# Second layer of a graph network: source rows turned one group ahead and scored three groups behind, and the update's input rows added on TensorE

## The chip, the cores and the metric

The kernel runs on one core of one Trainium2 chip. The metric is the device time of one execution in microseconds (us); lower is better. A run of a kernel is compared as the median of its executions.

## The reference

Four graph layers are applied in turn to 50,000 nodes with 128 features, over 25,000 edges sorted by their destination. Each has a residual and a layer norm. The change touches the second layer alone:

```python
h_src = (x @ W_src).reshape(N, H, D)
h_dst = (x @ W_dst).reshape(N, H, D)
h_src_e = h_src[src]
e = jax.nn.leaky_relu(h_src_e + h_dst[dst], 0.2)
s = jnp.einsum('ehd,hd->eh', e, attn)
...
alpha = exp / (denom[dst] + 1e-08)
out = jax.ops.segment_sum((h_src_e * alpha[..., None]).reshape(-1, H * D), dst, num_segments=N)
out = out @ W_out + b_out
out = out + x
...
out = (out - mu) * jax.lax.rsqrt(var + LN_EPS) * gamma + beta
```

The layer's result is added to `x` once more and normed a second time, as every layer's is.

## The kernel before

Edges stand in 25,088 slots: 128 partitions of `J` = 196, worked in 49 groups of `ET` = 4 slots, a group being 128 x 4 rows of 128 float32. A row that is computed from a destination stands in the last slot of that destination's edges. Layers run one after the other, and within the second layer there are three stages, each of which ends before the next begins:

1. **The gather stage.** For every group, GpSimd (POOL) gathers the four source rows with four indirect DMAs into one of four places (`hbuf`, line 1749), and SP loads the destination rows (`load_raw`, line 2084). VectorE (DVE) spreads each destination's row over its edges (`spread_rows`, one multiplication at L849 and four dependent additions at L853). TensorE (PE) turns the eight tiles (`project`, L1430 and L1432, into PSUM banks 0 to 3), ScalarE (ACT) copies them to SBUF (`project` of ACT, L1112), PE multiplies them with `W_src` and `W_dst` (L1408: `h_src` into bank 4 or 5, the sum into bank 6 or 7), ACT keeps `h_src` in `H` (L1112) and 0.2 times the sum in `bufb` (L1129), and DVE makes the score (`score1`: the maximum of `bufb` and the bank at L865, times `attn` at L867, summed per head at L868).
2. **The softmax and the sums over edges**, which nothing here changes.
3. **The update stage.** DVE divides and finishes the sums (`aggregate`, L691 and L697, into `bufc`), PE turns them (`turn_agg`, L1479), ACT copies them (`turn_agg` of ACT, L1112), PE multiplies with `W_out` on top of the bias (`times_wout`, L1408, in bank 2), DVE adds the input rows and takes their mean and variance (`y1`: the addition at L728, then L585 and L588), POOL makes the inverse root (`root`, L1809 to L1816) and `x + beta` (`x_beta`, L1852), ACT scales (`y_scaled`, L1150), DVE multiplies with `gamma`, adds and takes the second statistics (`z1`, L738, L741, L585, L588), POOL makes the second root, ACT scales again (`out1`, L1159), PE turns the result (`turn_out`, L1497), ACT copies it, PE multiplies for the third layer (`to_rows`, L1408, banks 3 and 4), and ACT copies those out (`keep_rows`). SP loads the input rows and stores both results.

Every engine runs its own list in order, and the order is written by hand: `skewed(engine, [(part, lag), ...])` emits, for step s, each part for group s - lag in the order of the list, with the first and last steps written out and the middle in a loop. Semaphores hold an engine in `hold` until the other is done. These are the lists that the change touches:

```python
skewed(dve, [(spread_rows(1), 0), (score1, 1)])
groups(act, project)
skewed(pe, [(project, 0)], 4)
skewed(dve, {0: [(aggregate, 0), (out0, 1)],
             1: [(y1, 1), (aggregate, 0), (z1, 2)]}[k])
skewed(act, [(keep_turned, 5), (turn_agg, 0), (y_scaled, 1), (out1, 3), (keep_rows, 6)])
skewed(pe, [(turn_agg, 0), (turn_out, 4), (times_wout, 0), (to_rows, 5)])
```

In the gather stage PE also waits before its products until the score of two groups back has read the bank, and POOL gathers group g once PE has turned group g - 4. In the update, `times_wout` of a group waits until `y1` of the group before it is done with bank 2.

Of the kernel before, what the change touches and what calls it, by code (L numbers as in the profile page):

```python
# [16 lines left out]
ALU = mybir.AluOpType  # L17
# [68 lines left out]
def hold(eng, sem, value):  # L86

    if isinstance(sem, From):
        sem, value = sem.sem, value + sem.base
    eng.wait_ge(sem, value)  # L90
    if not isinstance(value, int):
        eng.nop(nofuse=True)

# [50 lines left out]
def build(nc, x, src, dst, ew, ea, w0t, w_attn, bias0, w_src, w_dst, attn, w_out, b_out, gamma, beta,  # L144
          w2, a_src, a_dst, b2, b2t, w31, b31, w32, b32, out):
    ctx = ExitStack()
    with ctx:
# [180 lines left out]
        PS = [ctx.enter_context(nc.psum_tensor(f"ps{i}", [P, 512], fp32)) for i in range(8)]  # L328

# [136 lines left out]
        def _(dve):  # L466
# [213 lines left out]
            def slot_update(k):  # L680
# [4 lines left out]
                def aggregate(g, b, r, first):  # L685
                    c = Chain(dve, s_agg[k])
                    c.start(g, AGG[k])
                    hold(dve, s_cl[k][b], r * CLD[k] + CLD[k])
# [33 lines left out]
                def y1(g, b, r, first):  # L722
                    c = Chain(dve, s_y[1])
                    c.start(g, 1 + 2 * ET)
                    hold(dve, s_wm, g + 1)
                    if not first:
                        hold(dve, s_z, g * Z1 - Z1)
                    c.inc(v.tensor_tensor(quad(bufd, b), PS[2][:, :].rearrange("p (j f) -> p j f", f=D),  # L728
                                          bufa[:, b, 0:ET, :], ALU.add))
                    stats(c, lambda i: bufd[:, b * ET + i, :], ET, 0, b)  # L730
                    c.finish()

                def z1(g, b, r, first):
# [5 lines left out]
                    if not first:  # L739
# [7 lines left out]
                             1: [(y1, 1), (aggregate, 0), (z1, 2)]}[k])  # L747
# [113 lines left out]
            def score1(g, b, r, first):  # L861
# [3 lines left out]
                c.link(v.tensor_tensor(bufb[:, b, 0:ET, :], bufb[:, b, 0:ET, :],  # L865
                                       PS[6 + b][:, :].rearrange("p (j f) -> p j f", f=D), ALU.max))
                c.link(v.tensor_tensor(bufb[:, b, 0:ET, :], bufb[:, b, 0:ET, :], bc(attn_bc[:], ET), ALU.mult))  # L867
                c.inc(v.tensor_reduce(S[:, :, bass.ds(back(g) * ET, ET)].rearrange("p h j -> p j h"),  # L868
                                      bufb[:, b, 0:ET, :].rearrange("p j (h f) -> p j h f", f=HD), AX.X, ALU.add))
                c.finish()  # L870

            skewed(dve, [(spread_rows(1), 0), (score1, 1)])
# [235 lines left out]
        def _(act):  # L1108
# [10 lines left out]
            def project(g, b, r, first):  # L1119
# [4 lines left out]
                move(bufT[:, b, ET:2 * ET, :], PS[2 + b][:, :].rearrange("p (j f) -> p j f", f=P), s_ev[1])  # L1124
                hold(act, s_mm[1], g + 1)
                move(H[:, bass.ds(back(g) * ET, ET), 0:D], PS[4 + b][:, :].rearrange("p (j f) -> p j f", f=D), s_he[1])
                if not first:
                    hold(act, s_sv[1], g * 3 - 3)
                a.activation(bufb[:, b, 0:ET, :], PS[6 + b][:, :].rearrange("p (j f) -> p j f", f=D),  # L1129
                             ACT.Copy, scale=0.2).then_inc(s_he[1], 1)  # L1130
# [6 lines left out]
            def slot_update(k):  # L1137
# [132 lines left out]
            groups(act, project)  # L1270
# [133 lines left out]
        def _(pe):  # L1404
# [20 lines left out]
            def project(g, slot, r, first):  # L1425
                b = slot % 2
                hold(pe, s_ga[1][slot], r * 64 + 64)
                hold(pe, s_sp[1], g * (ET + 1) + ET)
                for i in range(ET):
# [42 lines left out]
            def slot_update(k):  # L1472
# [9 lines left out]
                def times_wout(g, b, r, first):  # L1482
                    hold(pe, s_we, g + 1)
                    if not (isinstance(g, int) and g == 0):
                        hold(pe, s_y[1], g * (1 + 2 * ET))
                    mm(PS[2][:, :], ones3[:], b3[:, 3, 0:D].unsqueeze(1).broadcast_to([P, ET, D]), stop=False)
                    for i in range(ET):
                        o = PS[2][:, i * D:(i + 1) * D]
# [114 lines left out]
            skewed(pe, [(project, 0)], 4)  # L1603
# [119 lines left out]
        def _(pool):  # L1723
# [129 lines left out]
            skewed(pool, [(root(s_y[1], 1 + 2 * ET, s_rc[1], 0, ET, True), 1),  # L1853
# [359 lines left out]
```

## Time and profile before

| what | us |
|---|---|
| median of 3 runs | 4994.23 (4981.73 to 5011.25) |
| the profiled execution's own time | 4977.78 |
| its span from first to last instruction | 4976.0 |
| PE, DVE, ACT, POOL busy in the span | 2489.9, 3259.0, 2060.8, 3507.5 |
| gather stage of the second layer, from DVE's first to its last instruction | 1839.38 to 2188.26 |
| update stage, from DVE's first `aggregate` to PE's last `to_rows` | 2313.87 to 2781.24 |

Times in rows are us from the span's start. A row of a timeline gives start, length, engine, line, operation, output and input, the count of merged instructions, and in brackets how long the engine had been idle and what ended that. PEclk is the clock that TensorE was granted, as a share of 2.4 GHz; it has two levels, 2.4 and 1.2 GHz, so that a stretch's PEclk tells what share of it ran at either.

### The profile page before, as it was taken

The numbers are of one execution on the slowest core, as the hardware profiler recorded it, in microseconds if no ns is written. First come the engines' busy times: TensorE is split into PE (matmuls) and PEld (weight loads), VectorE is DVE, ScalarE is ACT, GpSimd is POOL, SyncE is SP. The second block draws the span as 40 slices with busy tenths as digits, with TensorE's granted clock in tenths as the row PEclk, the third lists the DMA queues.
The fourth block names the chain that finished last, engine by engine and source line by source line (L and its number), as shares of the span: only waits on it lengthen the run. The fifth ranks groups of instructions, "written<-read, shape, count | busy, mean of one in ns | idle before, by whom it ended". The sixth has DMA issues, their size and how long they took to land. (4 is left out here: it accounts for less than half of the span.)

```text
span 4976.0 us, 66063 instructions
## 1 busy us (share of the span) xinstructions
PE 2489.9 (50%) x14393; PEld 2005.0 (40%) x14393; DVE 3259.0 (65%) x11863; ACT 2060.8 (41%) x5047; POOL 3507.5 (70%) x3621
## 2 busy tenths in 40 slices
PE   2888888888600016631666444451000038988900
PEld 1777777677500016631555343441000025555500
DVE  5888888888668865578666576775444445445444
ACT  2777777777500002321555443452222222223266
POOL 5888888888487776621555676776777777777754
PEclk9999999999855558875666666765555569999955
DMA  2455555555332222210222476564333334444466
GB/s 85 167 181 185 190 191 192 192 191 186 143 100 66 82 79 78 75 37 16 86 89 83 153 227 190 178 197 138 110 120 109 111 87 87 83 82 89 74 207 209
DMA packets 342922, 640.12 MB, mean 129 GB/s; under 512 B 62657, under 2 KB 173870, under 8 KB 342700
## 3 DMA queue, kind: packets, MB, share of 16 engines
q1 hardware_dynamic: 244384, 498.82, 29.4%
q0 software_dynamic: 91296, 113.23, 11.1%
q10 hardware_dynamic: 7020, 25.60, 1.3%
q8 instruction: 79, 1.29, 0.1%
q14 instruction: 143, 1.17, 0.1%
HBM read 292.56 MB, written 348.92 MB: 129 GB/s over the span
## 5 line engine op out<-in xcount | busy, mean ns | idle before, releaser
L1112 ACT ACTIVATE work<-ps 128x512 f32<-128x512 f32 (+4 forms) x968 | 485.1, 536 | 690.2 <-PE ps L1408 232.9
L1861 POOL DMA_INDIRECT work<-t,gsrc x588 | 625.3, 1063 | 181.2 <-issue 167.3
L1749 POOL DMA_INDIRECT work<-t,gsrc x392 | 404.0, 1031 | 172.4 <-issue 109.3
L1952 POOL DMA_INDIRECT acc<-work,idx_add x196 | 310.4, 1583 | 132.5 <-ACT work L1112 78.6
L1777 POOL TENSOR_TENSOR rs<-rs,half 128x8 f32<-128x8 f32 x196 | 365.8, 1866 | 16.3
L1408 PE MATMUL ps<-wext,H 128*128 128x130 f32 x2352 | 370.4, 299 | 0.0
L1408 PEld LDWEIGHTS ps<-wext,H 128*128 128x128 f32 x2352 | 359.4, 214 | 24.6 <-issue 17.9
L904 DVE TENSOR_TENSOR S<-work,S 128x7 f32<-128x7 f32 x84 | 14.0, 167 | 467.6 <-DMA work<-t,gsrc 467.6
L1637 PE MATMUL ps<-ident,colv 128*1 128x128 f32 x3 | 1.1, 373 | 614.4 <-DVE colv L996 614.4
L1896 POOL DMA_INDIRECT acc<-work,dscat x196 | 255.5, 1304 | 70.4 <-issue 70.4
L1284 ACT ACTIVATE work<-work,B 128x128 f32<-128x128 f32 x588 | 190.2, 391 | 266.7 <-DVE work L948 263.8
L1408 PE MATMUL ps<-H,wext 128*128 128x512 f32 x588 | 280.0, 599 | 9.6 <-ACT H L1112 9.6
L1766 POOL DMA_INDIRECT slot_of_node<-slot_i,dscat x196 | 230.3, 1175 | 62.5 <-issue 62.5
L1243 ACT ACTIVATE work<-ps 128x390 f32<-128x390 f32 (+1 forms) x441 | 182.2, 467 | 216.6 <-DMA t<-work 206.3
L1749 POOL DMA_INDIRECT work<-in_x,src_i x196 | 223.3, 1139 | 64.1 <-issue 64.1
L1408 PE MATMUL ps<-wext,work 128*128 128x130 f32 x1180 | 266.5, 384 | 1.3 <-ACT work L1112 1.3
L1749 POOL DMA_INDIRECT gsrc<-slot_of_node,src_i x196 | 217.6, 1110 | 64.5 <-issue 63.0
L1408 PEld LDWEIGHTS ps<-wext,work 128*128 128x128 f32 x1180 | 250.0, 287 | 27.3 <-ACT work L1112 19.8
L1637 PEld LDWEIGHTS ps<-ident,colv 128*1 128x1 f32 x3 | 0.2, 79 | 614.9 <-DVE colv L996 614.9
L1749 POOL DMA_INDIRECT work<-in_x,dstc x196 | 209.8, 1070 | 53.3 <-issue 53.3
L757 DVE BATCH_NORM_STATS2 st<-H 128x6 f32<-128x128 f32 x1176 | 241.8, 279 | 5.0
L1618 PE MATMUL ps<-ident,H 128*128 128x128 f32 x392 | 95.1, 417 | 282.7 <-DVE H L978 282.7
(336 smaller groups left out, 8704.2 us busy)
## 6 DMA issues: line engine op xcount, KB each, us to landing
t<-work SPq DMA_DIRECT2D x144, 520.0 KB
t<-H SPq DMA_DIRECT2D x96, 512.0 KB, 4.0
work<-t SPq DMA_DIRECT2D x84, 455.0 KB, 5.3
work<-t SPq DMA_DIRECT2D x147, 256.0 KB, 2.9
sums_now<-work SPq DMA_DIRECT2D x84, 448.0 KB, 2.8
t<-work SPq DMA_DIRECT2D x56, 455.0 KB, 3.2
H<-in_x SPq DMA_DIRECT2D x48, 512.0 KB
acc<-H SPq DMA_DIRECT2D x48, 512.0 KB, 5.0
```

The source lines that it names most:

```text
L757: last = v.bn_stats(st[:, which, i, :], src_of(i))
L1112: a.activation(to, of, ACT.Copy).then_inc(sem_, 1)
L1243: a.activation(drow[:, n % 4, 3 * k:3 * k + w, :], PS[2 + k][:, 0:w * EXT].rearrange("p (j e) -> p j e", e=EXT), ACT.Copy, scale=2.0).then ...
L1284: last = a.activation(gate[:, b, r, :], gate[:, b, r, :], ACT.Tanh, scale=l_inv[:, lo + r:lo + r + 1])
L1408: return t.matmul(to, w, m, start=start, stop=stop)
L1618: last = t.transpose(PS[q][:, (r - i) * P:(r - i + 1) * P], H[:, lo + r, 0:D], ident[:])
L1749: q.indirect_dma_start(out=to, out_offset=None, in_=table, in_offset=bass.IndirectOffsetOnAxis(ap=rows_, axis=0)).then_inc(sem_, 16)
L1766: q.indirect_dma_start(out=slot_of_node[:, :], out_offset=bass.IndirectOffsetOnAxis(ap=dscat[:, j:j + 1], axis=0), in_=slot_i[:, j:j + 1], ...
L1777: c.inc(q.tensor_tensor(root_of, root_of, half[:], ALU.pow))
L1861: q.indirect_dma_start(out=got[:, n % 3, i, :], out_offset=None, in_=t2[k - 2][:, :], in_offset=bass.IndirectOffsetOnAxis(ap=gsrc[:, lo + ...
L1896: q.indirect_dma_start(out=acc[:, :], out_offset=bass.IndirectOffsetOnAxis(ap=dscat[:, lo + i:lo + i + 1], axis=0), in_=x3o[:, b, i, :], i ...
L1952: q.indirect_dma_start(out=acc[:, :], out_offset=bass.IndirectOffsetOnAxis(ap=idx_add[:, g % 2, i:i + 1], axis=0), in_=bufb[:, g % 2, i, : ...
```

## The change

In the gather stage, PE's `project` becomes `turn_rows`, which runs a group ahead, and `project` with the products alone; ACT's becomes `keep_turned_rows` and `keep_products`, the latter one step later; the sum is kept unscaled in one of four places of `bufb`, so that PE's bank is free once ACT has copied it, and `score1` runs three groups behind and takes the maximum of 0.2 times the sum and the sum from that copy. In the update, the input rows go into the bank of `times_wout` as one more product with the identity, banks 2 and 5 take turns, DVE's addition goes away, the first statistics and ACT's `y_scaled` read the bank, and `aggregate` stands first in DVE's list. The wait for the load of the input rows moves from DVE to PE, and SP's next load waits for `times_wout` in place of `y1`.

```diff
-                    hold(dve, s_cl[k][b], r * CLD[k] + CLD[k])
+                    if k == 0:
+                        hold(dve, s_cl[k][b], r * CLD[k] + CLD[k])
...
                 def y1(g, b, r, first):
-                    c.start(g, 1 + 2 * ET)
+                    c.start(g, 2 * ET)
                     hold(dve, s_wm, g + 1)
-                    if not first:
-                        hold(dve, s_z, g * Z1 - Z1)
-                    c.inc(v.tensor_tensor(quad(bufd, b), PS[2][:, :].rearrange("p (j f) -> p j f", f=D),
-                                          bufa[:, b, 0:ET, :], ALU.add))
-                    stats(c, lambda i: bufd[:, b * ET + i, :], ET, 0, b)
+                    stats(c, lambda i: PS[2 + 3 * b][:, i * D:(i + 1) * D], ET, 0, b)
...
-                             1: [(y1, 1), (aggregate, 0), (z1, 2)]}[k])
+                             1: [(aggregate, 0), (y1, 1), (z1, 2)]}[k])
...
-                c.link(v.tensor_tensor(bufb[:, b, 0:ET, :], bufb[:, b, 0:ET, :],
-                                       PS[6 + b][:, :].rearrange("p (j f) -> p j f", f=D), ALU.max))
-                c.link(v.tensor_tensor(bufb[:, b, 0:ET, :], bufb[:, b, 0:ET, :], bc(attn_bc[:], ET), ALU.mult))
+                e = edge_sums(b)
+                c.link(v.scalar_tensor_tensor(e, e, 0.2, e, ALU.mult, ALU.max))
+                c.link(v.tensor_tensor(e, e, bc(attn_bc[:], ET), ALU.mult))
...
-            skewed(dve, [(spread_rows(1), 0), (score1, 1)])
+            skewed(dve, [(by_two(spread_rows(1)), 0), (score1, 3)], 4)
...
+            def keep_products(g, slot, r, first):
+                b = slot % 2
                 hold(act, s_mm[1], g + 1)
                 move(H[:, bass.ds(back(g) * ET, ET), 0:D], PS[4 + b][:, :].rearrange("p (j f) -> p j f", f=D), s_he[1])
                 if not first:
-                    hold(act, s_sv[1], g * 3 - 3)
-                a.activation(bufb[:, b, 0:ET, :], PS[6 + b][:, :].rearrange("p (j f) -> p j f", f=D),
-                             ACT.Copy, scale=0.2).then_inc(s_he[1], 1)
+                    hold(act, s_sv[1], g * 3 - 9)
+                move(edge_sums(slot), PS[6 + b][:, :].rearrange("p (j f) -> p j f", f=D), s_he[1])
...
                     hold(act, s_rc[1], g * 4 + 4)
+                    if not first:
+                        hold(act, s_z, g * Z1 - Z1)
...
-                        y = bufd[:, b * ET + i, :]
-                        last = a.activation(y, y, ACT.Identity, scale=rs[:, 0, b, i:i + 1], bias=nmr[:, b, i:i + 1])
+                        last = a.activation(bufd[:, b * ET + i, :], PS[2 + 3 * b][:, i * D:(i + 1) * D], ACT.Identity, scale=rs[:, 0, b, i:i + 1], bias=nmr[:, b, i:i + 1])
...
-            groups(act, project)
+            skewed(act, [(by_two(keep_turned_rows), 0), (keep_products, 1)], 4)
...
-            def project(g, slot, r, first):
+            def turn_rows(g, slot, r, first):
...
+            def project(g, slot, r, first):
+                b = slot % 2
                 hold(pe, s_ev[1], g * 2 + 2)
                 if not (isinstance(g, int) and g < 2):
                     hold(pe, s_he[1], (g - 1) * 2)
-                    hold(pe, s_sv[1], g * 3 - 5)
...
                 def times_wout(g, b, r, first):
                     hold(pe, s_we, g + 1)
-                    if not (isinstance(g, int) and g == 0):
-                        hold(pe, s_y[1], g * (1 + 2 * ET))
-                    mm(PS[2][:, :], ones3[:], b3[:, 3, 0:D].unsqueeze(1).broadcast_to([P, ET, D]), stop=False)
+                    hold(pe, s_cl[1][b], r * CLD[1] + CLD[1])
+                    if not first:
+                        hold(pe, s_ys, g - 1)
+                    bank = PS[2 + 3 * b]
+                    mm(bank[:, :], ones3[:], b3[:, 3, 0:D].unsqueeze(1).broadcast_to([P, ET, D]), stop=False)
+                    mm(bank[:, :], ident[:], bufa[:, b, 0:ET, :], start=False, stop=False)
...
-            skewed(pe, [(project, 0)], 4)
+            skewed(pe, [(turn_rows, 0), (project, 1)], 4)
...
-                            hold(sp, s_y[1], (g - 1) * (1 + 2 * ET))
+                            hold(sp, s_wm, g - 1)
```

PE's list at the start of the gather stage, groups 0 and 1, before (a row is line, operation, output and input with bank numbers; banks 0 to 3 take turned rows, 4 and 6 the products of an even group):

```order
L1430 MATMUL ps0<-ident,work 128x128 x4
L1432 MATMUL ps2<-ident,work 128x128 x4
L1408 MATMUL ps4<-wsrc,work 128x128
L1408 MATMUL ps6<-wsrc,work 128x128
L1408 MATMUL ps6<-wdst,work 128x128
```

and in the change:

```order
L1442 MATMUL ps0<-ident,work 128x128 x4
L1444 MATMUL ps2<-ident,work 128x128 x4
L1442 MATMUL ps1<-ident,work 128x128 x4
L1444 MATMUL ps3<-ident,work 128x128 x4
L1418 MATMUL ps4<-wsrc,work 128x128
L1418 MATMUL ps6<-wsrc,work 128x128
L1418 MATMUL ps6<-wdst,work 128x128
```

The turns of group 1 now stand ahead of the products of group 0, and so on for every pair of groups.

DVE's list in the same place, from the spreading of group 1 on, before (L849 and L853 spread, L865 to L868 score):

```order
L849 TENSOR_TENSOR work<-work,endm 128x4x128
L853 SCALAR_TENSOR_TENSOR work<-work,cont 128x128 x4
L865 TENSOR_TENSOR work<-work,ps6 128x512
L867 TENSOR_TENSOR work<-work,attn_bc 128x512
L868 TENSOR_REDUCE S<-work 128x4x8
```

and in the change, from the spreading of group 3 on, the first that a score follows:

```order
L856 TENSOR_TENSOR work<-work,endm 128x4x128
L860 SCALAR_TENSOR_TENSOR work<-work,cont 128x128 x4
L873 SCALAR_TENSOR_TENSOR work<-work 128x512
L874 TENSOR_TENSOR work<-work,attn_bc 128x512
L875 TENSOR_REDUCE S<-work 128x4x8
```

The score's first operation reads SBUF alone, and it is that of group 0, no longer of the group before the one just spread.

DVE's list in the update, one step, before (L728 to L588 is `y1`, L691 and L697 `aggregate`, the rest `z1`):

```order
L728 TENSOR_TENSOR work<-ps2,work 128x512
L585 BN_STATS st<-work 128x6 x4
L588 BN_AGGR mvs<-st 128x2 x4
L691 SCALAR_TENSOR_TENSOR H<-Cf,firstm,H 128x128 x4
L697 TENSOR_TENSOR work<-H,B 128x512
L738 TENSOR_TENSOR work<-work,gam_bc 128x512
L741 TENSOR_TENSOR work<-work 128x512
```

and in the change:

```order
L702 SCALAR_TENSOR_TENSOR H<-Cf,firstm,H 128x128 x4
L708 TENSOR_TENSOR work<-H,B 128x512
L595 BN_STATS st<-ps5 128x6 x4
L598 BN_AGGR mvs<-st 128x2 x4
L745 TENSOR_TENSOR work<-work,gam_bc 128x512
L748 TENSOR_TENSOR work<-work 128x512
```

The addition is gone, `aggregate` stands ahead of the first statistics, and these read a bank.

## Rows read from the trace of the kernel before

**Rows 1.** Busy time by stretch: gather stage, update stage, dense DVE stretch of layer one.

```profile
core 0: us, PE busy (x) PEld busy (x) DVE busy (x) ACT busy (x) POOL busy (x), PEclk, DMA share, GB/s
1839.38:2188.26 348.88, 222.72 (x1568) 208.22 (x1568) 201.57 (x391) 105.67 (x197) 208.79 (x196) 0.88 0.27 74
...
2313.87:2781.24 467.37, 294.63 (x1323) 247.94 (x1323) 310.05 (x1176) 240.91 (x684) 254.53 (x440) 0.61 0.24 81
1500.00:1800.00 300.00, 0.00 (x0) 0.00 (x0) 262.89 (x906) 13.37 (x45) 229.73 (x207) 0.50 0.25 77
```

**Rows 2.** Waits in the gather stage: us in total, times, longest.

```profile
DVE work L865 <- ACT work L1129: 90.7, 47, 11.3
...
POOL work L1749 <- PE ps L1432: 61.0, 37, 3.3
```

**Rows 3.** Groups by line, gather stage, POOL: busy, mean ns, idle before.

```profile
L1749 POOL DMA_INDIRECT work<-t,gsrc x196 | 208.6, 1064 | 112.7 <-PE ps L1432 61.0 <-issue 49.9 <-DMA work<-t,gsrc 1.7
```

**Rows 4.** Timeline of DVE in the gather stage.

```profile
2006.46 0.69 DVE L865 TENSOR_TENSOR work<-work,ps 128x512 f32<-128x512 f32 x1 [1.79 <-ACT work L1129]
...
2008.99 0.69 DVE L849 TENSOR_TENSOR work<-work,endm 128x512 f32<-128x512 f32 x1 [0.18 <-issue]
...
2012.25 0.69 DVE L865 TENSOR_TENSOR work<-work,ps 128x512 f32<-128x512 f32 x1 [0.26 <-ACT work L1129]
```

**Rows 5.** Timeline of POOL in the gather stage.

```profile
2006.22 0.94 POOL L1749 DMA_INDIRECT work<-t,gsrc  x1 [0.45 <-PE ps L1432]
...
2009.07 1.42 POOL L1749 DMA_INDIRECT work<-t,gsrc  x1 [0.30 <-issue]
```

**Rows 6.** Timeline of PE in the gather stage at 1.2 GHz.

```profile
2168.29 1.19 PE L1408 MATMUL ps<-wsrc,work 128*128 128x128 f32 x4 [1.75 <-DVE S L868]
...
2173.11 0.63 PE L1408 MATMUL ps<-wdst,work 128*128 128x128 f32 x2
```

**Rows 7.** One line of the update, L728: durations, first and last start.

```profile
L728 DVE TENSOR_TENSOR work<-ps,work x49: 691/692/693, 2320.0 to 2751.4; 128x512 f32<-128x512 f32 x49
```

**Rows 8.** Timeline of DVE in the update.

```profile
2543.50 0.69 DVE L728 TENSOR_TENSOR work<-ps,work 128x512 f32<-128x512 f32 x1 [1.94 <-PE ps L1408]
...
2550.48 0.38 DVE L588 BATCH_NORM_AGGREGATE mvs<-st 128x2 f32<-128x6 f32 x4
2552.86 0.69 DVE L728 TENSOR_TENSOR work<-ps,work 128x512 f32<-128x512 f32 x1 [2.00 <-PE ps L1408]
```

**Rows 9.** Timeline of ACT in the update.

```profile
2549.36 0.60 ACT L1112 ACTIVATE work<-ps 128x512 f32<-128x512 f32 x1 [2.75 <-PE ps L1479]
...
2553.46 0.22 ACT L1112 ACTIVATE sdt<-ps 128x6 f32 x2
```

**Rows 10.** Timeline of PE in the update at 1.2 GHz.

```profile
2550.30 0.59 PE L1408 MATMUL ps<-b,ones 128*128 128x512 bf16 x1 [0.24 <-issue]
2550.68 1.91 PE L1408 MATMUL ps<-wout,work 128*128 128x128 f32 x8
2553.82 0.48 PE L1408 MATMUL ps<-b,ones 128*128 128x390 bf16 x1 [1.23 <-ACT sdt L1112]
...
2555.51 0.74 PE L1408 MATMUL ps<-wext,work 128*128 128x130 f32 x2
2557.38 1.09 PE L1479 MATMUL ps<-ident,work 128*128 128x128 f32 x4 [1.12 <-DVE work L697]
```

**Rows 11.** Timeline of PE in the update at 2.4 GHz.

```profile
2736.29 0.33 PE L1408 MATMUL ps<-b,ones 128*128 128x390 bf16 x1 [1.65 <-ACT sdt L1112]
...
2737.18 0.44 PE L1408 MATMUL ps<-wext,work 128*128 128x130 f32 x2
2739.43 0.63 PE L1479 MATMUL ps<-ident,work 128*128 128x128 f32 x4 [1.81 <-DVE work L697]
```

**Rows 12.** Timeline of PE in layer one: four float32 products of 512 columns.

```profile
723.15 1.88 PE L1408 MATMUL ps<-H,wext 128*128 128x512 f32 x4
```

**Rows 13.** DMA issues by line: count, KB each, median us to landing.

```profile
work<-t SPq DMA_DIRECT2D x147, 256.0 KB, 2.9
```

More of the change, by code:

```diff
@@ L92, in hold, with by_two, body @@
         eng.nop(nofuse=True)
+def by_two(part):
+    def body(g, slot, r, first):
+        part(g, slot % 2, r * 2 + slot // 2, isinstance(g, int) and g < 2)
+    return body
 def back(g):
@@ L328, in build, with edge_sums @@
         PS = [ctx.enter_context(nc.psum_tensor(f"ps{i}", [P, 512], fp32)) for i in range(8)]
+        def edge_sums(n):
+            return bufb[:, n // 2, n % 2 * ET:(n % 2 + 1) * ET, :]
         def bc(ap, n):
@@ L864, in score1 @@
                 hold(dve, s_he[1], g * 2 + 2)
-                c.link(v.tensor_tensor(bufb[:, b, 0:ET, :], bufb[:, b, 0:ET, :],
-                                       PS[6 + b][:, :].rearrange("p (j f) -> p j f", f=D), ALU.max))
-                c.link(v.tensor_tensor(bufb[:, b, 0:ET, :], bufb[:, b, 0:ET, :], bc(attn_bc[:], ET), ALU.mult))
+                e = edge_sums(b)
+                c.link(v.scalar_tensor_tensor(e, e, 0.2, e, ALU.mult, ALU.max))
+                c.link(v.tensor_tensor(e, e, bc(attn_bc[:], ET), ALU.mult))
                 c.inc(v.tensor_reduce(S[:, :, bass.ds(back(g) * ET, ET)].rearrange("p h j -> p j h"),
-                                      bufb[:, b, 0:ET, :].rearrange("p j (h f) -> p j h f", f=HD), AX.X, ALU.add))
+                                      e.rearrange("p j (h f) -> p j h f", f=HD), AX.X, ALU.add))
                 c.finish()
-            skewed(dve, [(spread_rows(1), 0), (score1, 1)])
+            skewed(dve, [(by_two(spread_rows(1)), 0), (score1, 3)], 4)
             scan_messages(1, softmax(1))
@@ L1116, in _, with keep_turned_rows @@
             a.activation(lew[:], lew[:], ACT.Ln, bias=one[:, 0:1]).then_inc(s_aset, 1)
-            def project(g, b, r, first):
+            def keep_turned_rows(g, b, r, first):
                 hold(act, s_tr[1], g + 1)
@@ L1428, in project @@
                 hold(pe, s_sp[1], g * (ET + 1) + ET)
+                if not (isinstance(g, int) and g < 2):
+                    hold(pe, s_ev[1], (g - 1) * 2)
                 for i in range(ET):
@@ L1483, in times_wout @@
                     hold(pe, s_we, g + 1)
-                    if not (isinstance(g, int) and g == 0):
-                        hold(pe, s_y[1], g * (1 + 2 * ET))
-                    mm(PS[2][:, :], ones3[:], b3[:, 3, 0:D].unsqueeze(1).broadcast_to([P, ET, D]), stop=False)
+                    hold(pe, s_cl[1][b], r * CLD[1] + CLD[1])
[4 more added lines that the diff above has]
+                    mm(bank[:, :], ident[:], bufa[:, b, 0:ET, :], start=False, stop=False)
                     for i in range(ET):
-                        o = PS[2][:, i * D:(i + 1) * D]
+                        o = bank[:, i * D:(i + 1) * D]
                         last = mm(o, bufT[:, 0, i, :], wout[:], start=False, stop=i == ET - 1)
@@ L1852, in x_beta @@
                 q.tensor_tensor(bufa[:, b, ET:2 * ET, :], bufa[:, b, 0:ET, :], bc(bet_bc[:], ET), ALU.add).then_inc(s_xb, 1)
-            skewed(pool, [(root(s_y[1], 1 + 2 * ET, s_rc[1], 0, ET, True), 1),
+            skewed(pool, [(root(s_y[1], 2 * ET, s_rc[1], 0, ET, True), 1),
                           (root(s_z, Z1, s_rc2, 1, ET, True, True, 0.25), 2), (x_beta, 0)])
```

## Prediction

> **What bounds the kernel now.** I first read the busy times by stretch, for the two stages that the change touches [rows 1]. The gather stage takes 348.9 us for 49 groups, 7.12 each; PE, DVE and POOL are busy 64%, 58% and 60% of it, so none of them fills it, and PE's clock reads 0.88 (24% of the time at 1.2 GHz). The update takes 467.4 us; PE is busy 63%, DVE 66%, and the clock reads 0.61 (78% of the time at 1.2 GHz). The stretch of 125.6 us between them (2188.26 to 2313.87) is not touched, and each stage ends before the next begins, so what a stage loses the kernel loses.
>
> Then the waits of the gather stage [rows 2]: DVE's score stood 90.7 us, in 47 of 49 groups, until ACT had kept the sum of the group just spread; POOL stood 61.0 us until PE had turned the rows four groups back. The timeline of DVE shows the form: the wait was 1.79 before one score and 0.26 before the next [rows 4].
>
> For the update I read one line's first and last start: L728 runs every 8.99 us ((2751.4 - 2320.0) / 48) [rows 7], which leaves 467.4 - 48 x 8.99 = 36 us for the first group and the drain. In a step of DVE from 2543.50 to 2552.86, 9.36 us, 2.00 are a wait for PE's product with `W_out`, at the end of the step [rows 8]: sums, PE's turns, ACT's copy, PE's product, DVE's addition are one chain around four engines.
>
> I take half a per cent, 25 us, as what a measurement of this kernel can tell from no change.
>
> **The gather stage, part by part.** Score three groups behind: the product for a score is now issued two DVE steps before it. The chain that has to fit is turns, products and copies. At 1.2 GHz the products take 5.45 (2168.29 to 2173.74) [rows 6] and eight turns 2 x 1.09, the update's four of the same shape being 1.09 [rows 10]; with ACT's two copies of 0.60 each and handovers that is about 9.4, against two steps of 5.8. So the wait should go, and it is covered even at the lower level. What is late next: DVE alone, and POOL alone.
>
> - DVE: 348.9 - 90.7 = 258.2; giving back the shortest wait seen, 0.26, 47 times, 270.4, which is 5.52 per group. The maximum becomes a scalar-tensor-tensor of the same shape; L865 and L849, one with an operand in a bank and one without, both take 0.69 [rows 4], so I charge nothing. The four places cost no instruction.
> - POOL: 208.6 busy and 112.7 idle less the 61.0 for PE [rows 3], 260.3; with 0.45, the short wait seen [rows 5], given back 37 times, 277, or 5.65 per group. But a gather took 0.94 beside L865 and 1.42 beside L849 [rows 4, 5], and DVE will stand less. Lower bound 5.65 (now); upper bound four gathers of 1.42 + 0.30, 6.88. The nearest row for POOL beside a DVE that hardly rests is the stretch in layer one where DVE is 88% busy: 207 indirect DMAs in 300 us [rows 1], 1.45 each, 5.80 per four. I take 5.8 and POOL as the stage's bound.
> - ACT's list: the copy of the turned rows of a group now stands ahead of the products' of the group before; ACT is 30% busy (105.67 of 348.88) [rows 1], so this costs nothing, and if it were on the path it would be 1.2 a group.
> - PE: turns a group ahead wait for a spread row and a gather, and the products queue behind them; these have the two steps of slack above. SP's loads of the destination rows are unchanged (2.9 to landing [rows 13], issued one DVE step ahead).
>
> Sum: 49 x 5.8 = 284, and 12 at the end: the last gather's landing (2.9, as for the loads), two sets of products at 2.4 GHz (half of 5.45 each), ACT's two copies (1.2) and a score (three times 0.69 with gaps, 2.4). 296, **53 us less**. From both sides: 49 x 5.52 + 12 = 282 (66 less) to 49 x 6.88 + 12 = 349 (nothing).
>
> **The update, part by part.** DVE's addition goes: 0.69 [rows 8]. With `aggregate` first, PE's turns and product of a group have the whole rest of the DVE step and the next `aggregate` to finish in. DVE alone then needs 9.36 - 2.00 - 0.69 = 6.67 per group. Statistics and ACT's scaling read a bank in place of SBUF; by the equal 0.69 above I charge nothing, with 0.1 a group, 5 us, to either side.
>
> A loop of ACT and PE comes close to that. In ACT's list a group's copy of turned sums is followed by `y_scaled`, `out1` and `keep_rows`: 2549.36 to 2553.68, 4.32 [rows 9]. PE's `to_rows` waits for the last of them (0.14 later), and PE's next turns stand behind it. At 1.2 GHz that is 4.32 + 0.14 + 2.43 (2553.82 to 2556.25) + 1.09 + 0.14 = 8.12 [rows 10]; at 2.4 GHz 4.32 + 0.14 + 1.33 (2736.29 to 2737.62) + 0.63 + 0.14 = 6.56 [rows 11].
>
> PE alone gains a float32 product of 512 columns with the identity. Four instructions of that shape, two for each product, took 1.88 in layer one [rows 12], so 0.94 for one at 2.4 GHz and 1.88 at 1.2. PE's step at 1.2 GHz: two sets of turns 2.18, bias and `W_out` 2.29 (2550.30 to 2552.59), identity 1.88, `to_rows` 2.43, together 8.8 [rows 10]; at 2.4 GHz 1.26 + 1.15 + 0.94 + 1.33 = 4.7.
>
> So at 2.4 GHz DVE (6.67) and the loop (6.56) nearly tie; two chains of equal length that meet three times a step do not run free of waits, and I add three handovers of 0.14: 7.1. At 1.2 GHz PE is the bound, 8.8 and one handover, 8.9. Which level? PE would be busy nearly all of a step at 1.2 GHz, and 4.7 of 7.1, 66%, at 2.4 GHz. The gather stage with PE busy 64% reads 0.88, the update with 63% reads 0.61 [rows 1]; the update's PE stands in short pieces at 1.2 GHz and most of that standing goes. I take the gather's 0.88: 0.76 / 7.1 + 0.24 / 8.9 groups per us, 7.46 per group. 48 x 7.46 + 36 = 394, **73 us less**. From both sides: 48 x 6.67 + 36 = 356 (111 less) to 48 x 8.9 + 36 = 463 (4 less).
>
> The small parts: `times_wout` now waits for the load and for `y_scaled` two groups back, with `to_rows` and the next turns queued behind; the load is issued a step ahead (2.9 [rows 13]) and `y_scaled` of that group stands earlier in ACT's own list than the copy that PE waits for anyway. SP's load is released by the product in place of the statistics, earlier; two stores queue behind it, due two groups later. POOL's work, 254.5 in 467.4 [rows 1], is 5.2 a group and stays beside DVE's 6.67.
>
> **Sum.** 53 + 73 = 126 off the profiled execution's own time of 4977.8: 4852. That execution is 16 us under the median of the runs shown, so I add half of it: **4860 us**.
>
> **The rivals.**
> - *PE's clock in the update stays where it is* (15%). For it: 0.61 with PE as busy as in the gather stage. Against: PE's standing shrinks. Price: 0.22 / 7.1 + 0.78 / 8.9 gives 8.43 a group, 441, 27 less; with the gather's 53, 4906.
> - *POOL takes back the gather stage* (11%). For it: 1.42 beside an operation of DVE on SBUF, and the score's first operation now is one. Against: 0.94 was still seen in the same step. At the worst row the stage stays at 349 and the kernel ends at 4913.
> - The Trainium skill, "SBUF — State Buffer", section "SBUF: two separate sides", names such a mechanism: DVE and GpSimd share a port pair that is an exclusive lock, and a DVE operation with two SBUF inputs holds it against a GpSimd operation that reads SBUF, for the whole instruction. By that rule the score's first operation, which had one input in a bank, becomes a further holder, and the time would move toward this rival's 4913. The trace agrees as far as one gather goes: 0.94 beside L865, 1.42 beside L849 [rows 4, 5].
> - *Both stages run at their floors* (10%): 66 + 111 less, 4809. For it, both floors are of work that the rows show; against, engines that tie rarely do.
> - *Slower* (4%): the added product and waits keep PE the bound at 1.2 GHz in both stages. PE's 7.63 a group in the gather (5.45 + 2.18) makes 49 x 7.63 + 12 = 386, 37 more; the update at 8.9 and three more handovers, 9.3, 482, 15 more: 5038 with the 8. It decides once the gather stage's clock falls under 0.61, where a mixture of 5.8 and 7.63 reaches today's 7.12. Against: 0.88 now, with PE standing more than it will.
> - That the change doesn't do what it says, the score still waiting for its own group, is excluded by the lists: the product stands two DVE steps ahead.
>
> **How the numbers follow.** My case, 60%, spans 4825 to 4895: the gather between 45 and 65 less, the update between 45 and 90. The range of 4805 to 4920 adds the two dearer rivals and most of the floors; outside lie the slower case, the end of the floors case and tails, under 2 in 10. Faster by over 25 us: all but the slower rival and a little, 0.94; within: 0.03; slower: 0.03.
>
> **What would show it.** In the gather stage: no wait of the score for ACT beyond 0.3, the wait of POOL for PE down to about 0.45 a time, gathers of 1.1 to 1.2 in the mean, 296 us. In the update: L728's operation gone, DVE's wait before its first statistics under 0.5, the stretch's PEclk near 0.9, 394 us. I am wrong if the clock stays at 0.61 there, if gathers near 1.4 make POOL's step over 6.4, or if a new wait as long as the old one stands before the second statistics, where DVE needs ACT's `y_scaled`.

## The result, and the profile after

The changed kernel takes 4834.11 us (median of 4 runs, 4829.92 to 4849.56) beside 4995.18 for the kernel before: ratio 0.9673, 95% interval 0.9646 to 0.9700. The profiled execution took 4829.92 (span 4828.2) beside 4977.78, 147.9 less; the prediction's sum had 126 less. Busy time by stretch, kernel after, gather stage and update (columns as in [rows 1]):

```profile
core 0: us, PE busy (x) PEld busy (x) DVE busy (x) ACT busy (x) POOL busy (x), PEclk, DMA share, GB/s
1841.42:2121.28 279.86, 197.43 (x1568) 189.49 (x1568) 200.86 (x391) 107.24 (x197) 210.61 (x196) 0.93 0.33 92
2246.91:2623.16 376.25, 249.74 (x1421) 187.78 (x1421) 277.76 (x1127) 233.65 (x684) 264.01 (x440) 0.90 0.30 101
```

The gather stage went from 348.9 to 279.9, 69 less; the update from 467.4 to 376.3, 91 less. The stretch between them stayed at 125.6. The stages lost 160, the span 148: the part ahead of the gather stage is 2 longer, the part behind the update 10 (2205.0 in place of 2194.8). Nothing of either was edited. The profiled execution of before is 17 under its median (4977.78 beside 4995.18), and in the fourteen profiles of this study the part behind the update lies between 2194.8, before's own, and 2229.1; so I put the 12 down to scatter. The medians are 161 apart, as the stages are.

Waits in the gather stage, kernel after (total, times, longest):

```profile
ACT work L1119 <- PE ps L1444: 97.2, 42, 25.2
...
POOL work L1766 <- issue: 59.1, 194, 0.3
PE ps L1442 <- DVE work L860: 32.2, 19, 2.1
...
DVE work L873 <- ACT work L1119: 14.2, 12, 3.3
```

L873 is the first operation of the score, L1766 the gathers. The 90.7 us of the score and the 61.0 of POOL [rows 2] are 14.2 and nothing; of the 14.2, 10 are four waits in the first and last groups of the stage (2.55, 3.05, 1.21 and 3.28). Groups by line of POOL in that stretch, after:

```profile
L1766 POOL DMA_INDIRECT work<-t,gsrc x195 | 209.6, 1075 | 59.4 <-issue 59.1 <-DMA work<-t,gsrc 0.3
```

Beside [rows 3] a gather is as long as it was (1075 ns, 1064 before) and POOL stands only for its own issue, 0.30 a time: 269.0 us without a break. DVE hardly stands either. Its timeline, after:

```profile
1994.45 0.69 DVE L856 TENSOR_TENSOR work<-work,endm 128x512 f32<-128x512 f32 x1 [0.18 <-issue]
...
1997.62 0.69 DVE L873 SCALAR_TENSOR_TENSOR work<-work 128x512 f32<-128x512 f32 x1 [0.27 <-DVE work L860]
1998.42 0.69 DVE L874 TENSOR_TENSOR work<-work,attn_bc 128x512 f32<-128x512 f32 x1
1999.33 0.69 DVE L875 TENSOR_REDUCE S<-work 128x512 f32 x1 [0.22 <-DVE work L874]
1999.94 0.68 DVE L856 TENSOR_TENSOR work<-work,endm 128x512 f32<-128x512 f32 x1
```

From one L856 to the next it is 5.49, with no wait for another engine (the wait of 1.79 in [rows 4] is gone); over the whole stage the 49 starts of L856 lie 5.50 apart in the mean. Two engines run through at the same pace.

Waits in the update, after, up to 2617, ahead of the last copies (L1418 are PE's products, L1119 ACT's copies, L1160 `y_scaled`, L1833 the end of POOL's root, L595 the first statistics):

```profile
PE ps L1418 <- ACT sdt L1119: 84.9, 46, 4.6
...
ACT work L1160 <- POOL nmr L1833: 45.4, 27, 3.7
DVE st L595 <- PE ps L1418: 32.6, 24, 4.2
```

The same wait of DVE for the product with `W_out`, before:

```profile
DVE work L728 <- PE ps L1408: 92.1, 49, 4.3
```

It fell from 92.1 us in 49 steps to 32.6 in 24; the addition of [rows 8] is gone. What PE waits for now is ACT's last copy of an output group (84.9). The step is read from one line, as in [rows 7]; first the line of after, then part of DVE's timeline:

```profile
L745 DVE TENSOR_TENSOR work<-work,gam_bc x49: 654/659/1441, 2259.9 to 2599.8; 128x512 f32<-128x512 f32 x49
```

```profile
2451.18 0.66 DVE L745 TENSOR_TENSOR work<-work,gam_bc 128x512 f32<-128x512 f32 x1
...
2457.82 0.66 DVE L745 TENSOR_TENSOR work<-work,gam_bc 128x512 f32<-128x512 f32 x1
...
2464.73 0.89 DVE L595 BATCH_NORM_STATS2 st<-ps 128x6 f32<-128x128 f32 x4 [1.68 <-PE ps L1418]
```

(2599.8 - 2259.9) / 48 is 7.08 a group, 8.99 before. The step from 2451.18 is 6.64, and the next, with the wait of 1.68, is 8.2. From 2300 on most steps alternate between 6.64 and about 7.25 with PEclk at 1.00; the step of 8.2 is one of eight, between 2341 and 2540, that take 8.2 to 8.7 with PEclk at 0.79 or 0.80.

### The profile page after: what moved, and what is told of

The parts are those of the page before. It is cut to its first block and busy times, and to the rows that moved or that the text cites. A ratio compares the mean times of both kernels' runs of the same rounds, so it can differ in the third digit from the quotient of the medians.

```text
span 4828.2 us, 65933 instructions
## 1 busy us (share of the span) xinstructions
PE 2434.2 (50%) x14491; PEld 1940.3 (40%) x14491; DVE 3225.0 (67%) x11814; ACT 2055.9 (43%) x5047; POOL 3534.9 (73%) x3621
## 5 line engine op out<-in xcount | busy, mean ns | idle before, releaser
L1878 POOL DMA_INDIRECT work<-t,gsrc x588 | 641.5, 1091 | 181.2 <-issue 170.7
L1119 ACT ACTIVATE work<-ps 128x512 f32<-128x512 f32 (+4 forms) x1017 | 511.3, 540 | 610.4 <-PE ps L1418 214.0
L1766 POOL DMA_INDIRECT work<-t,gsrc x392 | 405.8, 1035 | 119.5 <-issue 119.2
L1418 PE MATMUL ps<-wext,H 128*128 128x130 f32 x2352 | 378.2, 303 | 0.0
L1418 PEld LDWEIGHTS ps<-wext,H 128*128 128x128 f32 x2352 | 366.4, 218 | 25.1 <-issue 17.6
L1913 POOL DMA_INDIRECT acc<-work,dscat x196 | 253.6, 1294 | 70.3 <-issue 70.3
L1418 PE MATMUL ps<-H,wext 128*128 128x512 f32 x588 | 279.8, 598 | 9.6 <-ACT H L1119 9.6
L1766 POOL DMA_INDIRECT work<-in_x,src_i x196 | 225.8, 1152 | 64.0 <-issue 64.0
L1766 POOL DMA_INDIRECT gsrc<-slot_of_node,src_i x196 | 217.4, 1109 | 64.5 <-issue 63.1
L1766 POOL DMA_INDIRECT work<-in_x,dstc x196 | 212.8, 1086 | 53.4 <-issue 53.4
L1418 PE MATMUL ps<-wext,work 128*128 128x130 f32 x1180 | 248.3, 365 | 1.4 <-ACT work L1119 1.4
L1287 ACT ACTIVATE F<-F 128x21 f32<-128x21 f32 x84 | 18.7, 222 | 530.0 <-DVE F L922 530.0
L1442 PE MATMUL ps<-ident,work 128*128 128x128 f32 x196 | 31.8, 286 | 420.2 <-DMA work<-t,gsrc 374.5
```

The source lines that it names most:

```text
L1119: a.activation(to, of, ACT.Copy).then_inc(sem_, 1)
L1418: return t.matmul(to, w, m, start=start, stop=stop)
L1766: q.indirect_dma_start(out=to, out_offset=None, in_=table, in_offset=bass.IndirectOffsetOnAxis(ap=rows_, axis=0)).then_inc(sem_, 16)
L1878: q.indirect_dma_start(out=got[:, n % 3, i, :], out_offset=None, in_=t2[k - 2][:, :], in_offset=bass.IndirectOffsetOnAxis(ap=gsrc[:, lo + ...
L1913: q.indirect_dma_start(out=acc[:, :], out_offset=bass.IndirectOffsetOnAxis(ap=dscat[:, lo + i:lo + i + 1], axis=0), in_=x3o[:, b, i, :], i ...
```

## Experiments

Each kernel was compared with the kernel before on its chip. Where stages are compared they run as above: from the first spread to the scan, and from the first sum to the last copy of the output rows.

**1 and 2. Each stage's edits alone.** The diff of `gather_part` is `by_two`, `edge_sums`, `score1`, the two `keep_` parts, `turn_rows` and their lists; that of `update_part` is the rest.

> The gather stage's edits alone (the update as before). My theory: the two stages stand one after the other and share nothing but the stretch between, so this kernel has the changed kernel's gather stage (280 us in place of 349) and the update of before (467): about 69 us less than before, ratio 0.986. Rival: the clock or the transfers of one stage reach into the other, so the gather stage here is not 280, or the update not 467, by more than 8 us.

> The update's edits alone (the gather stage as before). My theory: gather stage 349, update 376 in place of 467: about 91 us less than before, ratio 0.982; with the run of the gather stage's edits alone the two savings add up to that of the whole change within 10 us. Rival, as above: one of the stages comes out more than 8 us from these.

`gather_part`: 4932.57, ratio 0.9878 (0.9843 to 0.9913); `update_part`: 4905.55, ratio 0.9811 (0.9775 to 0.9847). Windows, first of `gather_part`, then of `update_part` (gather stage and update in each):

```profile
1840.62:2121.12 280.50, 195.29 (x1568) 187.13 (x1568) 200.82 (x392) 107.56 (x197) 211.25 (x196) 0.94 0.33 92
2246.73:2712.65 465.92, 297.25 (x1323) 249.79 (x1323) 309.98 (x1176) 241.13 (x684) 252.10 (x440) 0.59 0.24 82
```

```profile
1841.70:2191.41 349.71, 223.30 (x1568) 208.77 (x1568) 201.34 (x392) 105.57 (x197) 208.05 (x196) 0.88 0.26 74
2316.97:2692.46 375.49, 249.65 (x1421) 188.15 (x1421) 275.14 (x1127) 233.45 (x684) 262.09 (x440) 0.90 0.30 101
```

All four stages are within 2 us of the expected ones: the stages are separate, and so are their clocks.

**3 and 4. Which part of the gather stage's edit.** `turns_not_ahead` has, on PE and ACT,

```diff
-skewed(act, [(by_two(keep_turned_rows), 0), (keep_products, 1)], 4)
+skewed(act, [(by_two(keep_turned_rows), 0), (keep_products, 0)], 4)
-skewed(pe, [(turn_rows, 0), (project, 1)], 4)
+skewed(pe, [(turn_rows, 0), (project, 0)], 4)
```

and `lag_two` only `(score1, 2)` in place of `(score1, 3)`.

> The changed kernel, but PE turns a group's rows and projects them in the same step, and ACT keeps both in the same step; the score stays three groups behind. Theory A (the score's lag alone removed the wait): PE's step at 2.4 GHz is 1.23 of turns, about 1.4 for ACT's two copies and 2.5 of products, near 5.2, still under DVE's 5.49, and the lag hides the rest: gather stage 280 to 300 us. Theory B (turning one group ahead is what took the wait away): PE stands for ACT's copies in each step, the clock falls, and the gather stage goes back to 330 us or more, PE's wait for ACT being the largest of the stage.

> The changed kernel with the score two groups behind in place of three. Theory A: the products of the scored group stand on PE right behind the turns of the group spread last, so between that spread and the score one DVE step of 5.49 must hold turns, products and ACT's copies: 1.23 + 2.5 + 1.2, about 5, at 2.4 GHz, but 2.18 + 5.45 + 1.2, 8.8, at 1.2 GHz. So the wait of the score for ACT comes back in the steps at the lower clock: 20 to 60 us more in the gather stage. Rival: the wait was only the one group of lag too few, and two are as good as three: gather stage 280 within 5 us.

`turns_not_ahead`: 4828.95, ratio 0.9650 (0.9614 to 0.9685), gather stage 280.5. `lag_two`: 4888.78, ratio 0.9777 (0.9742 to 0.9813), gather stage 330.2. Windows of the gather stage, first of `turns_not_ahead`, then of `lag_two`, and waits of `lag_two`:

```profile
1837.93:2118.42 280.49, 192.46 (x1568) 180.71 (x1568) 201.08 (x391) 103.20 (x197) 210.62 (x196) 0.97 0.32 92
```

```profile
1833.67:2163.92 330.25, 241.51 (x1568) 236.73 (x1568) 200.69 (x391) 105.45 (x197) 206.25 (x196) 0.76 0.28 78
```

```profile
DVE work L873 <- ACT work L1119: 71.2, 26, 7.6
...
POOL work L1766 <- PE ps L1444: 42.0, 26, 3.0
```

Theory A held in both. Turning ahead is worth nothing beside a lag of three: without it PE stands 78 us for ACT's copies, but the stage is as long (280.5). The wait of `turns_not_ahead`:

```profile
PE ps L1418 <- ACT work L1119: 78.2, 49, 1.7
```

The third group of lag is worth 50 of the 69 us. With two, the score's wait for ACT is back, with it POOL's for PE, and the clock reads 0.76 in place of 0.93. The copy of the sum into four places, with PE's bank free as soon as ACT has copied it, was not undone alone, as the lag needs it; so its share is not known.

**5 to 7. Which engine bounds the gather stage now, and what lengthens a gather.** `stt_gather`:

```diff
-v.tensor_tensor(raw, raw, ends, ALU.mult)
+v.scalar_tensor_tensor(raw, raw, 1.0, ends, ALU.mult, ALU.mult)
-v.tensor_tensor(e, e, bc(attn_bc[:], ET), ALU.mult)
+v.scalar_tensor_tensor(e, e, 1.0, bc(attn_bc[:], ET), ALU.mult, ALU.mult)
```

`weave` issues the spread and the score as two generators that take turns, and waits for an operation only ahead of the next of its own chain; `weave_stt` has both edits:

```diff
-skewed(dve, [(by_two(spread_rows(1)), 0), (score1, 3)], 4)
+in_turn(spread1(t_ * 4 + q, q % 2, t_ * 2 + q // 2, False),
+        score1(t_ * 4 + (q - LAG), u, t_ + (q - LAG - u) // 4, False))
```

> The changed kernel; in the gather stage the two elementwise products of DVE that were tensor-tensor (by the row ends, by the attention weights) become scalar-tensor-tensor with a factor of 1.0, so that no tensor-tensor operation with two operands in SBUF is left there. Theory F (the form lengthens the gathers): in the changed kernel gathers of 1.17 to 1.43 stand beside L856 and L874 and gathers of 0.94 beside the scalar-tensor-tensor operations L860 and L873, so all gathers fall to 0.94 to 0.96, mean 1.075 before. Rival R (two operands in SBUF lengthen them, whatever the form, or it is the size of the operation): mean 1.07 or more. On the time, under F: if POOL alone bounds the changed stage, POOL's step falls from 5.48 to 4.98 and the stage from 280 to about 256; if DVE's own list bounds it (5.49), it stays at 280 within 3.

> The changed kernel; on DVE the operations of the spread and of the score three groups back are issued in turn (ends, leak, slot 3, attention, slot 2, sum, slot 1, slot 0), so that each waits less for the one before it in its own chain: six of the eight gaps of about 0.2 go, 1.0 of the step of 5.49. Theory D (DVE's list alone bounds the changed stage): the stage falls by 25 us or more, to 255 or less, until POOL's own step shows. Theory P (POOL's four gathers, 5.48 with what DVE lengthens, are a second bound of the same height): 275 to 280, and DVE now waits for PE's turns or for ACT.

> Both of the last two edits together. Under F and P together neither edit alone moves the time and both do: POOL's step is 4 x (0.95 + 0.30) = 5.0, DVE's about 4.5, so the stage is 49 x 5.0 + 12 = 257, about 23 us less than the changed kernel (ratio to before about 0.963). Under D alone it is no shorter than the woven list alone. If PE or ACT shows next (PE needs 7.6 in a step at 1.2 GHz), it stays over 265 and the clock of the stage falls under 0.9.

`stt_gather`: 4846.19, ratio 0.9690 (0.9646 to 0.9735), gather stage 279.4, gathers 1069 ns. Theory F fell. DVE and POOL side by side, timelines of `stt_gather` (there L876 is the score's first operation, L877 its product with `attn`, L858 the product of the spread):

```profile
1995.61 0.69 DVE L876 SCALAR_TENSOR_TENSOR work<-work 128x512 f32<-128x512 f32 x1 [0.27 <-DVE work L863]
1996.41 0.69 DVE L877 SCALAR_TENSOR_TENSOR work<-work,attn_bc 128x512 f32<-128x512 f32 x1
...
1998.14 0.69 DVE L858 SCALAR_TENSOR_TENSOR work<-work,endm 128x512 f32<-128x512 f32 x1 [0.17 <-issue]
```

```profile
1995.38 0.94 POOL L1769 DMA_INDIRECT work<-t,gsrc  x1 [0.30 <-issue]
1996.62 1.30 POOL L1769 DMA_INDIRECT work<-t,gsrc  x1 [0.30 <-issue]
1998.23 1.42 POOL L1769 DMA_INDIRECT work<-t,gsrc  x1 [0.30 <-issue]
```

The gather beside L876, which reads one tensor twice, takes 0.94; those beside L877 and L858, of the same form now and of the same length, take 1.30 and 1.42. But the first starts 0.23 ahead of L876, while the other two start inside L877 and L858. In an earlier step of the same run a gather starts inside L876, and takes as long:

```profile
1892.92 0.69 DVE L876 SCALAR_TENSOR_TENSOR work<-work 128x512 f32<-128x512 f32 x1 [0.27 <-DVE work L863]
```

```profile
1892.98 1.45 POOL L1769 DMA_INDIRECT work<-t,gsrc  x1 [0.30 <-issue]
```

The whole trace says the same. In `stt_gather` 84 gathers start while one of these three operations has more than 0.13 us left (40 in L858, 39 in L877, 5 in L876), and every one ends 0.81 to 0.83 after that operation does. The five of before that start inside L865, which has one operand in a bank, take 0.94 to 0.95, and so do the seven of `stt_gather` inside L878, a reduction of one tensor. So what lengthens a gather is to start inside an operation of DVE with two operands in SBUF, whatever its form and also where both are the same tensor. The other way round nothing is held up: L876 takes 0.69 with a gather under way.

`weave`: 4829.02, ratio 0.9669 (0.9633 to 0.9705), gather stage 273.7. `weave_stt`: 4823.18, ratio 0.9672 (0.9620 to 0.9724), 273.9, where theory F had promised 257. Of `weave`, POOL's line and two waits:

```profile
L1810 POOL DMA_INDIRECT work<-t,gsrc x195 | 203.3, 1043 | 59.4 <-issue 59.1 <-DMA work<-t,gsrc 0.3
```

```profile
PE ps L1486 <- DMA work<-t,gsrc: 391.4, 28, 347.4
...
DVE work L897 <- ACT work L1163: 48.1, 37, 4.5
```

DVE's list is shorter by its gaps, and DVE stands again, at the end of a chain that begins with PE waiting for a gather (28 times; 347.4 is the time ahead of the stage). POOL still does not stand: 203.3 + 59.4 of the 273.7, a step of 4 x (1.043 + 0.30) = 5.37 beside DVE's 5.49 in the changed kernel. So theory P held, though its 275 to 280 was a little high: POOL is a bound of its own, 2% under DVE's list. Part of POOL's step is itself standing for DVE, as the gathers that start inside DVE's operations are the longer ones: 195 x (1.075 - 0.944) = 26 us in the changed kernel, by the 0.944 of the gathers that start clear of them.

**8. The same form in the update.** `stt_update` makes L745 and L748 scalar-tensor-tensor with a factor of 1.0.

> The changed kernel; in the update DVE's product by gamma and its addition of the input term (L745, L748) become scalar-tensor-tensor with a factor of 1.0. Under F, POOL's operations beside them are no longer lengthened: L1829 falls from 1.21 to under 1.10, L1826 from 0.50 to under 0.35, and ACT's wait for POOL's root from 45 to under 25 us. If that wait is on the path the update falls by 10 us or more from 376; if DVE's list and PE's product bound it, it stays within 5. Rival R: no duration moves.

4829.44, ratio 0.9672 (0.9632 to 0.9713), update 374.8; L1829 takes 1210 ns (1208 in the changed kernel), L1826 496 as there. Rival R held.

**9 to 11. The three parts of the update, each undone.** `y1_first` changes one list:

```diff
-1: [(aggregate, 0), (y1, 1), (z1, 2)]
+1: [(y1, 1), (aggregate, 0), (z1, 2)]
```

`add_on_dve` drops the product with the identity and adds on DVE (with the waits of before for bank and load, `y_scaled` in place):

```diff
-mm(bank[:, :], ident[:], bufa[:, b, 0:ET, :], start=False, stop=False)
+c.inc(v.tensor_tensor(quad(bufd, b), PS[2 + 3 * b][:, :]..., bufa[:, b, 0:ET, :], ALU.add))
```

`one_bank` uses bank 2 for every group, so that the product waits one scaling more:

```diff
-hold(pe, s_ys, g - 1)
+hold(pe, s_ys, g)
```

> The changed kernel, but DVE's list in the update has the statistics of a group ahead of the next group's sums again. Theory O (the order carries the update's gain): between the sums and the statistics only one second part of 2.6 us is left for PE's turns 0.6, ACT's copy 0.6, PE's two products 2.2 and the handovers, 3.8 at 2.4 GHz and about 6.5 at 1.2 GHz, so DVE waits 1.2 to 4 in each step: update 376 to 430 or more, clock under 0.8. Rival: the gain is DVE's addition and the second bank; the order is worth under 10 us.

> The changed kernel, but the input rows are added by DVE again (reading the bank, writing SBUF, from which statistics and ACT's scaling read), and PE's product with the identity is gone; the order and the two banks stay. Theory D (DVE's list is the bound in most steps of the changed update): a step of DVE grows by 0.69 and a gap of 0.1, from 6.64 and 7.2 to 7.4 or more: update 376 to 391 to 400. Rival P (PE is what the steps over 6.64 wait for): PE sheds 1.0 at 2.4 GHz, and the update stays within 5 of 376.

> The changed kernel with one bank for the product in place of two: PE's product of a group waits until ACT has scaled the group before. The chain of one group is then statistics 1.3, POOL's root 1.9 to 2.4, ACT's scaling 1.5, PE's products 2.2, and handovers of 0.6: 7.5 to 8 at 2.4 GHz with nothing else in the way, so 8 to 9 a step: update 376 to 420 to 470. Rival: ACT's scaling is early enough that the second bank is worth under 10 us.

`y1_first`: 4944.45, ratio 0.9873 (0.9821 to 0.9925). `add_on_dve`: 4856.11, ratio 0.9716 (0.9683 to 0.9750). `one_bank`: 4984.40, ratio 0.9982 (0.9959 to 1.0006). Windows of the update in that order, then a wait of `y1_first` and two of `one_bank`:

```profile
2245.05:2733.53 488.48, 317.64 (x1421) 238.05 (x1421) 276.30 (x1127) 235.10 (x684) 248.68 (x440) 0.74 0.23 78
```

```profile
2244.96:2634.86 389.90, 229.39 (x1323) 190.01 (x1323) 305.26 (x1176) 242.00 (x684) 262.90 (x440) 0.83 0.29 98
```

```profile
2247.78:2766.15 518.37, 335.87 (x1421) 256.14 (x1421) 277.15 (x1127) 235.51 (x684) 264.23 (x440) 0.69 0.21 73
```

```profile
DVE st L595 <- PE ps L1418: 154.2, 49, 5.9
```

```profile
DVE st L595 <- PE ps L1418: 175.8, 49, 6.0
PE ps L1418 <- ACT work L1160: 150.2, 48, 5.5
```

Beside 376: the order undone costs 112, the second bank 142 (more than the 44 to 94 expected), DVE's addition 14. They don't add up, since order and bank each open the same chain: with either one undone, DVE waits for PE in all 49 steps, and the stage is longer than before the change (467). That PE's added product, which now stands in that chain, makes it longer is likely, but was not tried apart. The addition is a matter of DVE's list: 0.3 more in the step of 7.08 ((2611.6 - 2257.1) / 48 = 7.39 by the line of its product with `gamma`).

**12. A version that takes less than both.** `weave` and, in ACT's list of the update,

```diff
-[(keep_turned, 5), (turn_agg, 0), (y_scaled, 1), (out1, 3), (keep_rows, 6)]
+[(keep_turned, 5), (turn_agg, 0), (keep_rows, 6), (y_scaled, 1), (out1, 3)]
```

> The woven list of the gather stage (274 us seen) and, in the update, ACT's copies of the output rows taken ahead of its two scalings in its list. In the changed update PE stands 85 us for the last of these copies before it may write the rows' banks again, and its next turns and product stand behind. Theory L (this loop through ACT is what makes every other step 7.2 in place of 6.64): PE's wait falls under 30 us, DVE's wait for PE's product from 33 to under 15, and the update from 376 to 350 to 362: in all 4805 beside 4828 for the changed kernel. Rival: DVE's steps stay as they are since POOL's root or the lower clock makes them: update 370 or more.

4806.70 (4 runs, 4791.18 to 4829.23), ratio 0.9638 (0.9593 to 0.9684). That interval overlaps the changed kernel's; the stages tell more. Windows, and waits in the update:

```profile
1841.15:2112.75 271.60, 195.70 (x1568) 187.92 (x1568) 184.50 (x391) 107.34 (x197) 202.35 (x196) 0.93 0.34 95
2238.32:2585.64 347.32, 254.09 (x1421) 188.87 (x1421) 284.38 (x1127) 231.19 (x684) 263.55 (x440) 0.88 0.32 110
```

```profile
ACT work L1204 <- POOL nmr L1877: 69.5, 29, 3.6
...
DVE st L595 <- PE ps L1462: 4.5, 4, 3.8
...
PE ps L1462 <- ACT sdt L1163: 1.5, 1, 1.5
```

Theory L held: 29 off the update (375.3 in `weave` alone), 20 of them in the steps and 9 at the end, PE's wait for the copies from 84.9 to 1.5, DVE's for PE from 32.6 to 4.5. The stage even ends under the prediction's floor of 356, whose 36 for the first group and the drain are 27 here. ACT now waits longer for POOL's root (69.5 beside 45.4), without harm, as the copies PE needs no longer stand behind that wait.

## Why the prediction was right or wrong

The direction, the two stages that give it and, in the main, their mechanisms came as forecast; both sizes were too small, by 16 us in the gather stage and 18 in the update, and the untouched parts of the two profiles took 12 of it back.

- **Gather stage, 296 forecast, 279.9 measured.** That the score's wait goes with the lag was right (`lag_two`, `turns_not_ahead`), and that DVE and POOL are what is late next (`weave`). The term that was mis-sized is POOL's step of 5.8, taken from a stretch of layer one where DVE is 88% busy, in place of the 5.65 of this stage's own rows. Measured are 4 x (1.075 + 0.30) = 5.5; in the mean the gathers did not lengthen, and 49 times 0.3 is 15 of the 16. The 12 for the end measured 279.9 - 49 x 5.49 = 11. The forecast gathers of 1.1 to 1.2 were too long as well, and the score's waits for ACT, none of which was to be beyond 0.3, go up to 3.3 in the first and last groups and once to 1.97 between.
- **Turning ahead, costed at nothing**: right, 280.5 without it.
- **POOL takes back the stage**: it did not, though the score's first operation became what the rival says, one that can hold a gather up. In the changed kernel 88 of the 195 gathers start inside one of the three operations with more than 0.13 us left, 43 in L874, 44 in L856 and only one in L873, where it takes 1.21; nearly all the others near L873 start ahead of it and take 0.94. Where more start inside that operation, as in `weave` (19), the mean length is no higher (1043): what was wrong in this rival is its price, gathers of 1.42 throughout. The rows that it read, 0.94 beside L865 and 1.42 beside L849 [rows 4, 5], differ in the start too: 0.24 ahead of L865, 0.08 inside L849. With the rule that a DVE operation with two inputs in SBUF locks the shared port against GpSimd ("SBUF — State Buffer" of the Trainium skill, "SBUF: two separate sides") the trace agrees in all three operations, the score's first included (1.45 inside L876 of `stt_gather`).
- **Update, 394 forecast, 376.3 measured.** The end, 36, measured 376.3 - 48 x 7.08 = 36.4, and the clock 0.90 beside the 0.88 taken. The mis-sized term is the step: 7.46 was a mixture of 7.1 at 2.4 GHz and 8.9 at 1.2, and 7.08 is what all steps together take; DVE's own list runs in 6.64, 6.67 forecast. 48 times 0.38 is the 18 us. Some 7 of them are the weights: the stage's 0.90 takes in the first group and the drain, at 0.69 and 0.57, which the 36 holds already, and the 48 steps read 0.93, which would have made the mixture 7.3. The rest are steps that were forecast too long.
- **The loop of ACT and PE** was rightly named as nearly tied with DVE's list, but its length left POOL out: `y_scaled` stands in that loop and waits for POOL's root, 45.4 us in all. The three handovers that I added are no account of it. `weave_rows_early` shows that this loop, not DVE's list, is what holds the changed update over its floor.
- **The wait before the first statistics** was to be under 0.5; it is 32.6 / 49 = 0.67.
- **Reading a bank in place of SBUF, charged nothing**: right. The statistics take 283 ns from the bank and 281 from SBUF, ACT's scaling 459 beside 481 from SBUF before.
- **The slower rival** did not come. Something like it comes where the order is left as it was: PE's added product in a chain that is still closed (`y1_first`, 488 where the rival had 482). That the figures are close is chance: the rival had PE itself as the bound, and there PE is busy 318 of the 488 us, at a clock of 0.74, and DVE waits at the end of the chain.
- **Both floors** was the nearest rival: the gather stage reached its floor (282 forecast), the update stayed 20 over its own (356).

## What to carry to other kernels

When a wait for an engine's own product ends each step, count how many steps lie between the issue of that product and its use, and price the chain at the lower clock of PE: one group of lag too few cost 50 us of 280 here. An edit that moves work onto PE is worth something only once the order and a second bank have opened the chain: it paid 14 us with both, and with the old order the stage was 21 longer than before the change. When a loop through an in-order engine sets the step, put the copy that another engine waits for ahead of the work that waits itself: one line of ACT's list was worth 29 us of 376. Of two operations that stand side by side in a trace, see which started first before you conclude that one does or does not slow the other: the same operation of DVE left a gather at 0.94 or made it 1.45.

## What the runs showed of the hardware

An operation of POOL also holds up one of DVE, in the update of `weave_rows_early`. POOL's `x_beta` (L1913) there takes from 2458.41 to 2459.68; DVE's L745, as short as 0.66, begins at 2459.01 and takes 1.21, ending 0.54 after it. The next one of POOL's roots (L1873) starts inside DVE's L748 and takes 1.53, others of that stage as little as 1.03. By the rule cited above ("SBUF — State Buffer" of the Trainium skill, "SBUF: two separate sides") whichever of the two starts first keeps the port for its whole length; these rows agree, though a gather of POOL that starts first does not hold DVE up (experiment 5). Timelines of POOL and DVE:

```profile
2458.41 1.27 POOL L1913 TENSOR_TENSOR work<-work,bet_bc 128x512 f32<-128x512 f32 x1
...
2460.46 1.53 POOL L1873 TENSOR_TENSOR rs<-rs,half 128x4 f32<-128x4 f32 x1
```

```profile
2459.01 1.21 DVE L745 TENSOR_TENSOR work<-work,gam_bc 128x512 f32<-128x512 f32 x1
2460.40 0.69 DVE L748 TENSOR_TENSOR work<-work 128x512 f32<-128x512 f32 x1 [0.17 <-DVE work L745]
```

In the mean L745 takes 923 ns there and 719 in the changed kernel, so in a denser update this costs more: 0.26 over the shortest 0.66, in a step of 6.67 ((2571.1 - 2250.9) / 48).

The granted clock and PE's busy share did not go together from run to run: the gather stage reads 0.93 with PE busy 71% of it (197.4 of 279.9), 0.97 with 69% (192.5 of 280.5, `turns_not_ahead`) and 0.76 with 73% (241.5 of 330.3, `lag_two`), the same 1568 products in all three. The same products are busy longer at 1.2 GHz (2.43 beside 1.33 for `to_rows`, [rows 10, 11]), so such a share mixes cause and effect.
